# Edge blocks of a graph layer: projections in four 64x64 tiles, normalisation on ScalarE

**Profiler page.** How to read it: one execution, slowest core, us unless ns; L and a number is a source line. 1 busy time by engine, 2 the same in 40 slices (tenths; PEclk the granted TensorE clock), 3 DMA queues, 4 the chain that set the end, 5 groups by cost and what they waited for, 6 DMA issues and landing times.

```text
span 2086.0 us, 62919 instructions
## 1 busy us (share of the span) xinstructions
PE 1977.1 (95%) x19296; PEld 1898.1 (91%) x19296; DVE 1528.9 (73%) x5017; ACT 1205.4 (58%) x2087; POOL 1336.6 (64%) x1696
## 2 busy tenths in 40 slices
PE   6999999999999995999999999999999999999994
PEld 6999999999999995898999998999999998999984
DVE  5888888888888885667767767767766766776763
ACT  4888888888888884444444444444444444444441
POOL 2444444444444445688888878888888887888852
PEclk9999999999999997999999999999999999999997
DMA  6999999999999997555556666666666666666631
GB/s 238 365 398 396 396 394 398 398 394 396 398 394 397 397 396 258 154 151 164 171 171 185 185 175 190 195 186 196 199 189 196 204 190 193 205 199 193 207 118 43
DMA packets 172737, 535.82 MB, mean 257 GB/s; under 512 B 57851, under 2 KB 86173, under 8 KB 172692
## 3 DMA queue, kind: packets, MB, share of 16 engines
q1 hardware_dynamic: 118420, 325.42, 43.3%
q0 software_dynamic: 54272, 209.83, 31.4%
HBM read 326.57 MB, written 235.18 MB: 269 GB/s over the span
## 4 chain that ended last, share of the span: by engine, by line
issue 27%; POOL 26%; PE 4%; POOLq 2%; DVE 1%; ACT 1%; DMA 0%; ACTq 0%; DVEq 0%
POOL xs L530 9%; POOL out_dram L566 8%; POOL xd L530 3%; POOL rstd L559 3%; POOL edge_terms L530 2%; PE psum L605 1%; PE psum L580 1%; PE psum L611 1%; POOLq L57 1%; POOLq L530 1%; PE psum L590 0%; ACT xdT L688 0%; DMA xd<-in_x_dram,idx 0%; POOLq L58 0%; DVE res L728 0%
## 5 line engine op out<-in xcount | busy, mean ns | idle before, releaser
L237 PE MATMUL psum<-w_node,xT 128*128 128x130 f32 x4704 | 592.9, 276 | 2.2 <-DVE res L295 2.2
L237 PEld LDWEIGHTS psum<-w_node,xT 128*128 128x128 f32 x4704 | 559.1, 191 | 2.4 <-issue 2.4
L356 POOL TENSOR_SCALAR negmean<-part 128x1 f32<-128x1 f32 x392 | 202.7, 517 | 404.6 <-DVE res L295 403.4
L683 ACT COPY aggT<-psum 128x768 f32<-128x768 f32 x201 | 160.6, 799 | 511.9 <-PE psum L580 455.1
L265 ACT ACTIVATE junk<-res,negmean 128x768 f32<-128x768 f32 x392 | 368.2, 939 | 116.5 <-POOL negmean L356 116.5
L295 DVE SCALAR_TENSOR_TENSOR res<-psum,xin 128x384 f32<-128x384 f32 x784 | 401.4, 548 | 0.0
L605 PE MATMUL psum<-w_node,xdT 128*128 128x128 f32 x2412 | 313.8, 280 | 34.6 <-DVE res L728 34.4
L825 DVE TENSOR_SCALAR res<-res,negmean,rstd 128x768 f32<-128x768 f32 x201 | 127.9, 679 | 288.7 <-POOL rstd L559 288.7
L605 PEld LDWEIGHTS psum<-w_node,xdT 128*128 128x128 f32 x2412 | 286.8, 193 | 56.8 <-DVE res L728 56.8
L248 PE MATMUL psum<-ident,xin 128*128 128x128 f32 x2352 | 322.4, 274 | 11.1 <-DMA xin<-in_x_dram 11.1
L611 PE MATMUL psum<-w_agg,aggT 128*128 128x128 f32 x2412 | 312.5, 280 | 0.0
(11 more groups left out here) (84 smaller groups left out, 2275.8 us busy)
## 6 DMA issues: line engine op xcount, KB each, us to landing
xin<-in_x_dram SPq DMA_DIRECT2D x196, 768.0 KB, 7.4
out_dram<-res SPq DMA_DIRECT2D x195, 768.0 KB, 5.1
dst_row<-in_dst_rows_dram SPq DMA_DIRECT2D x100, 128.0 KB, 4.8
apart<-apart_rows SPq DMA_DIRECT2D x402, 3.0 KB
xd<-in_x_dram,idx POOLq DMA_INDIRECT x201
out_dram<-res,out_idx POOLq DMA_INDIRECT x201, 4.1
passed_terms<-wmd SPq DMA_DIRECT2D x200, 0.2 KB
edge_terms<-source_terms,idx POOLq DMA_INDIRECT x196
```

Of the source, the lines that this page charges most:

```text
L237: last = nc.tensor.matmul(ps[:, c // 3, c % 3, :], xT[:, t % 2, c * P:(c + 1) * P], w_node[:, c, :], start=True, stop=True)
L356: nc.gpsimd.tensor_scalar(negmean[:, s, j, :], part[:, s, j, 0:1], part[:, s, j, 1:2], -1.0 / F, ALU.add, ALU.mult).then_inc(mean_ready, 1)
```

**Timings so far.**

| | before |
|---|---|
| time, median of 3 runs (lowest to highest) | 2087.31 us (2086.57 to 2088.46) |
| profiled execution, its time / its span | 2088.2 us / 2086.0 us |
| busy over the span: PE, DVE, ACT, POOL | 95%, 73%, 58%, 64% |
| from 1200 to 1600 us: PE, DVE, ACT, POOL busy | 386.78, 278.38, 173.96, 321.30 us |
| granted TensorE clock from 1200 to 1600 us | 1.00 |
| from 900 to 2040 us, ACT waits for PE's zT before the copy to aggT | 412.8 us in 150 waits |
| from 900 to 2040 us, DVE waits for POOL's rstd before normalising | 278.2 us in 93 waits |
| from 900 to 2040 us, PE waits for DVE's res before the node projection | 34.0 us in 91 waits |
| from 900 to 2040 us, ACT's Square of a block, mean of one | 929 ns |
| share of the chain that ended last, from 1380 to 1440 us: issue, xs, out_dram | 48.7%, 17.0%, 14.5% |

**Computes.**

```python
hh = h.reshape(n, H, D)
ft = jnp.einsum('nhd,ed->nhe', hh, W_fc)
a1 = jnp.einsum('nhd,hd->nh', ft, attn_l)
a2 = jnp.einsum('nhd,hd->nh', ft, attn_r)
e = jax.nn.leaky_relu(a1[src] + a2[dst], negative_slope=NEG_SLOPE)
m = jax.ops.segment_max(e, dst, num_segments=n)
ee = jnp.exp(e - m[dst])
denom = jax.ops.segment_sum(ee, dst, num_segments=n)
alpha = ee / denom[dst]
agg = jax.ops.segment_sum(alpha[:, :, None] * ft[src], dst, num_segments=n)
res = jnp.einsum('nhd,ed->nhe', hh, W_res)
return jax.nn.relu((res + agg).reshape(n, H * D))
...
x = _layernorm(x + _L0_gnn_ref(x, L0_gnn_W_fc, L0_gnn_attn_l, L0_gnn_attn_r, L0_gnn_W_res, src, dst), axis=-1)
```

**Modification.** Both projections of an edge block are split into four 64x64 tiles of the TensorE array: row half i takes one head of a chunk, column half j takes one half of the 128 rows, and the two heads of a chunk land in two PSUM banks. VectorE's add_up becomes two passes, one for each bank, with a sum each. The normalisation moves from VectorE (subtract the mean, multiply) to ScalarE (scale and bias), for which VectorE first computes shift = negmean x rstd. Two waits of TensorE get an instruction of their own (`hold`).

```diff
+QUARTERS = ((0, 0), (1, 0), (0, 1), (1, 1))
...
+        def w_res_of(i):
+            return w_node[D * i:D * i + D, 0, D * i:D * i + D]
...
-            part2 = buf("part2", [P, R, 1])
+            part2 = buf("part2", [P, R, 2])
...
+            shift2 = buf("shift2", [P, R, 1])
+
+            proj = psum[:, 0:1024].rearrange("p (i w) -> p i w", i=2)[:, :, 0:C * D].rearrange("p i (c e) -> p i c e", c=C)
...
                     def project_node(b):
-                        wait(pe, res_set, b.n)
+                        hold(pe, res_set, b.n)
                         for c in range(C):
-                            nc.tensor.matmul(proj[:, c * P:(c + 1) * P], xdT[:, b.s, c * P:(c + 1) * P],
-                                             w_node[:, c, 0:P], start=(c % 4 == 0), stop=False)
+                            for i, j in QUARTERS:
+                                at, to = slice(D * i, D * i + D), slice(D * j, D * j + D)
+                                nc.tensor.matmul(proj[to, i, c, :], xdT[at, b.s, c * P + D * j:c * P + D * j + D],
+                                                 w_res_of(i), start=(c == 0), stop=False)
 
                     def project_sums(b):
-                        pe.wait_ge(aggT_set, b.n + 1)
+                        hold(pe, aggT_set, b.n + 1)
                         for c in range(C):
-                            last = nc.tensor.matmul(proj[:, c * P:(c + 1) * P], aggT[:, b.q, c * P:(c + 1) * P],
-                                                    w_agg[:], start=False, stop=(c in (3, C - 1)))
+                            for i, j in QUARTERS:
+                                at, to = slice(D * i, D * i + D), slice(D * j, D * j + D)
+                                last = nc.tensor.matmul(proj[to, i, c, :], aggT[at, b.q, c * P + D * j:c * P + D * j + D],
+                                                        w_agg[at, at], start=False, stop=(c == C - 1))
                         last.then_inc(proj_done, 1)
...
                             square(now.blks[0])
+                        if before:
+                            act.wait_ge(shift_set, before.p + 1)
+                            for e in before.blks:
+                                nc.scalar.activation(res2[:, e.s, :], res2[:, e.s, :], ACT.Identity,
+                                                     bias=shift2[:, e.s, :], scale=rstd2[:, e.s, :]).then_inc(norm_set, 1)
...
-                        nc.vector.scalar_tensor_tensor(out=res2[:, b.s, :], in0=proj, scalar=0.0, in1=xd[:, b.s, :],
-                                                       op0=ALU.max, op1=ALU.add, accum_out=part2[:, b.s, :]
-                                                       ).then_inc(res_set, 1)
+                        for i in range(2):
+                            last = nc.vector.scalar_tensor_tensor(
+                                out=res2[:, b.s, :].rearrange("p (c i e) -> p i c e", c=C, i=2)[:, i],
+                                in0=proj[:, i], scalar=0.0,
+                                in1=xd[:, b.s, :].rearrange("p (c i e) -> p i c e", c=C, i=2)[:, i],
+                                op0=ALU.max, op1=ALU.add, accum_out=part2[:, b.s, i:i + 1])
+                        last.then_inc(res_set, 1)
...
-                    def normalise(b):
+                    def shift(b):
                         dve.wait_ge(rstd_set, b.p + 1)
-                        for e in b.blks:
-                            nc.vector.tensor_scalar(res2[:, e.s, :], res2[:, e.s, :], negmean2[:, e.s, :],
-                                                    rstd2[:, e.s, :], ALU.add, ALU.mult).then_inc(norm_set, 1)
+                        nc.vector.tensor_tensor(shift2[:, b.slots, 0], negmean2[:, b.slots, 0], rstd2[:, b.slots, 0],
+                                                ALU.mult).then_inc(shift_set, 1)
```

More of the change, by code:

```diff
@@ L407, in gnn_program @@
             rstd2 = buf("rstd2", [P, R, 1])
-            proj = psum[:, 0:F]
+            shift2 = buf("shift2", [P, R, 1])
+            proj = psum[:, 0:1024].rearrange("p (i w) -> p i w", i=2)[:, :, 0:C * D].rearrange("p i (c e) -> p i c e", c=C)
             turned = psum[:, 2 * 512:2 * 512 + F]
@@ L428, in gnn_program @@
             (idx_set, out_idx_set, scaled_set, score_set, ahead_set, top_set, below_set, same_set, wm_set, rden_set,
-             den_set, alpha_set, var_set, rstd_set) = sems(
+             den_set, alpha_set, var_set, rstd_set, shift_set) = sems(
                 "idx_set out_idx_set scaled_set score_set ahead_set top_set below_set same_set wm_set rden_set "
-                "den_set alpha_set var_set rstd_set")
+                "den_set alpha_set var_set rstd_set shift_set")
             class Blk:
@@ L738, in add_up @@
                         dve.wait_ge(res_set, b.n + 1)
-                        nc.vector.tensor_scalar(negmean2[:, b.s, :], part2[:, b.s, :], -1.0 / F, None, ALU.mult
+                        nc.vector.tensor_scalar(negmean2[:, b.s, :], part2[:, b.s, 0:1], part2[:, b.s, 1:2],
+                                                -1.0 / F, ALU.add, ALU.mult
                                                 ).then_inc(mean_set, 1)
@@ L852, in step @@
                         if before:
-                            normalise(before)
+                            shift(before)
                     walk(dve, step)
```

**Effect.** The kernel now needs 5.4% more time.

The changed kernel takes 2202.61 us (median of 4 runs, 2193.55 to 2203.82) against 2087.86 us, a ratio of 1.0541 (95% interval 1.0512 to 1.0570): 115 us slower where 42 us faster was forecast. The profiled execution has a span of 2191.6 us.

What follows compares the result with a forecast made beforehand. The prediction took GpSimd to bound the edge phase, with TensorE nearly as full: 2087 - 44 = 2043 us, 2045 with something for the delayed copy to aggT; 2024 to 2082 us in 8 of 10 cases.

Steps and rivals of the forecast that it cites:

- GpSimd bounds the edge phase, and VectorE's normalisation lengthens its store by 0.45 us a step; on ScalarE that is won back, 44 us: Edge phase: the store behind rstd takes 1.45 us against 1.00 for the next; 0.45 us over 98 steps, 44 us.
- ScalarE has room: ScalarE, edge phase: normalisation, estimated at 0.93 us a block, fits in the 412.8 us it waits for zT.
- A projection in four tiles takes 0.9 to 1.34 us: TensorE, edge step: 48 records take 1.34 us at 28 ns, perhaps 0.9; four projections save 0.4 to 2 us.
- TensorE therefore keeps up, GpSimd stays the bound, 2045 us: Edge phase: TensorE must keep up with 11.6 us a step; GpSimd stays the bound, no more is gained.
- The way to a slower kernel: small records at 36 ns each: TensorE, edge steps: 1.73 us a projection, 12.6 us a step, about 2140 us; any slower outcome had chance 0.16.

Runs made afterwards that it cites:

- the body with 1,744: Changed kernel with the node projection in two tiles of 64 rows by 128 columns, the sums' projection still in four: 2241.04 us, ratio 1.0723.
- the announcement: Changed kernel with one more instruction, a branch prefetch hint, at the top of each lap of TensorE's edge loop: 2171.48 us, ratio 1.0396.

**Why the prediction was wrong.**

The main cause of the measured outcome: with its projections in four tiles, TensorE's loop body for four steps grew from 976 to 2,128 matmul and weight-load instructions, and its code no longer stayed from lap to lap. Inside the loop (from 980 to 1950 us) the instruction queue moved 195 packets where it had moved none. Each of the 20 branches back took TensorE 5.0 to 6.9 us instead of 0.2, 118 us in all, and behind it TensorE worked at half the clock for some us (the stop shown ends at 1422.57 us, and the granted clock stays at 0.50 to 1430 us). With that branch taken away, by writing TensorE's loop out, the changed kernel takes 2048.75 us instead of 2202.61: 154 us for 20 branches back, 7.7 us each. The branch takes 5.0 us in the kernel before as well, with no other change, when its body is made three times as long (2110.59 us against 2088.03).

Point by point:

- *GpSimd bounds the edge phase, and VectorE's normalisation lengthens its store by 0.45 us a step; on ScalarE that is won back, 44 us.* This held and was a little low. With the normalisation moved alone the kernel takes 2034.81 us, 53 us less; the first store behind rstd falls from 1.45 to 1.04 us, and a step from 12.0 to some 11.45 us. With the four tiles alone, and the normalisation on VectorE, that store still takes 1.45 us. So it is VectorE's pass that lengthens the store; by what means is not shown. The sum left out that GpSimd's starts of the xd transfers become shorter too (mean 1109 ns instead of 1237 between 900 and 1990 us), and that TensorE, busy for 399.68 of 400 us, then sets the pace.
- *ScalarE has room.* This held. A pass takes 1.02 us instead of the estimated 0.93, and the kernel with this half alone is faster.
- *A projection in four tiles takes 0.9 to 1.34 us.* This held: 0.93 us, against 1.50 for the full tiles.
- *TensorE therefore keeps up, GpSimd stays the bound, 2045 us.* This is the step that failed. It charged TensorE for the time its records take and put nothing down for their number. The prediction named 48 records a projection and costed each of them, but not the 532 matmuls and weight loads a step against 244, nor that the loop unrolls four steps. The steps ahead of the loop, which are written out, do take 10.9 to 12.2 us; in the loop two of four take 14 to 19, in all laps but the last, because TensorE stops at the head of the lap.
- *The way to a slower kernel: small records at 36 ns each.* It named the right half of the change and the wrong mechanism. The four tiles alone take 2220.19 us, with records as fast as hoped: 0.93 us for 48, 19 ns each. Its sum was low as well: four projections at 1.73 us instead of 1.43 add 1.2 us to 11.6, which makes 12.8 and not 12.6 us a step, about 2155 us and not 2140.

The clock is a consequence. It falls to 0.50 while TensorE stands, and makes the turn of xd behind the stop 1.49 us instead of 0.82; in the loop written out, with the same tiles, the mean granted clock is 0.972 instead of 0.928.

How long a body can be and still stay is shown only within bounds. In the kernel before, the branch back over 976 matmuls and weight loads took 0.2 us, with no packet moved from 980 to 1950 us; the body with 1,744 was fetched anew in each lap (9 packets from 1374.6 to 1429.9 us, which is one lap, and branches back of 5.1 to 6.5 us). So code stayed with 976 and did not with 1,744, and where between the two the bound lies stays open.

The gain and the loss together: the normalisation on ScalarE gives 53 us, the four tiles alone lose 132 us, and both together lose 115 us. Without the branch back both together still take 14 us more than the normalisation alone. TensorE has stops of up to 3.0 us left there, for nothing that the profile shows; that these account for the 14 us, and are for code, is not shown.

**What to carry to other kernels.**

A change that splits matmuls is to be costed twice: by the time of its records, and by the instructions that it adds to a loop's body. Where the instruction queue is quiet before, multiply the new instructions by the steps that the body unrolls; where the code no longer stayed, with 1,744 and 2,128 matmuls and weight loads in a lap, each lap paid 4.5 to 6.9 us at its branch back, and behind the two stops read for it the granted clock was still 0.50 for 7 to 12 us. Three things show it: the packets of the instruction queue inside the loop, a wait that returns once a lap at the same line, and, most directly, the time of the loop's branch itself in the view by source line, 0.2 us where the code stayed and 4.5 to 6.9 us where it did not (2.0 to 4.7 us with the announcement).

**What was not expected of the hardware.**

- A lap of 976 matmuls and weight loads cost no fetch (no instruction packet from 980 to 1950 us), one of 1,744 did (220 packets over the run, 25 before).
- A branch back to code that had not stayed took 4.7 to 5.2 us in the long body of full tiles, and 5.0 to 6.9 us in the changed kernel; 0.2 us where the code stayed.
- The same small tiles without a branch back cost far less, though nearly as much code is fetched: 219 packets, and 2048.75 us where the loop took 2202.61.
- Two tiles of 64x128 are no faster than full ones for this projection (1.56 against 1.50 us), four of 64x64 are (0.93 us).
- Announcing the branch back recovered 31 of the 154 us.
